# An industry block between the slot rows and their copies, and small work moved along a four-layer graph network

### What is the reference?

```python
x = _layernorm(x + L0(x, H, adj, ...))       # hypergraph attention and an "industry" mean
x = _layernorm(x + L1(x, adj, ...))          # attention with a graph product
x = _layernorm(x + L2(x, adj, ...))          # graph products, per-node weights and bias
x = _layernorm(x + L3(x, 0, params, adj))    # two graph products with weights

def L0(...):
    h = x @ W
    alpha = softmax(where(H.T > 0, leaky_relu(h @ a_node), NEG))     # per hyperedge
    agg = einsum('ben,bnf->bef', alpha, h)
    beta = sigmoid((h @ a_gn)[:, None, :] + (agg @ a_ge)[:, :, None])
    all_he = elu(beta * h + (1 - beta) * agg)
    industry = einsum('nm,bmf->bnf', adj / deg, x @ W_ind)
    se = tanh(elu(agg) @ fcW + fcb) @ av
    g = einsum('bne,benf->bnf', softmax(where(H > 0, se, NEG)), all_he)
    coefs2 = softmax(attn_scores(stack([industry, g])))
    return sum(coefs2 * stack([industry, g]))

def L2(...):
    w = einsum('nd,dkio->nkio', embedding, weight); b = einsum('nd,do->no', embedding, bias)
    return einsum('bnki,nkio->bno', x_g, w) + b
```

### Which lines change?

Industry block 4 moves from behind `gather(1)` to between the slot rows' matmuls and the transposes of their copies. The blocks behind it move up by one, so the slot loop has one fewer. The flags and the closing industry block are issued one slot earlier. The remainder of the last adjacency tile and the test of the nodes' degrees move ahead of the slot loop on VectorE, and one low-bits sum on ScalarE. The branch for unfit nodes is taken before the last slot is finished and not after it. The `keep_clock` matmuls are distributed anew, the bias product is split over two places, the residual of the first layer is formed by two VectorE instructions in place of GpSimd and VectorE ones, and in the third layer TensorE folds tiles 5 and 7.

```diff
...
                 ins.then_inc(sm_sum, 1)
+                industry([4])
                 pe.wait_ge(sm_A, 1)
...
                 gather(1)
-                industry([4, 5])
+                industry([5, 6])
...
-                between = {0: lambda: industry([6]), 1: lambda: industry([7]), 6: flags, 7: industry_low}
+                between = {0: lambda: industry([7]), 5: flags, 6: industry_low}
...
-                keep_clock(3, 2)
+                keep_clock(6, 2)
...
                     for t in tiles(h):
                         ins = pe.matmul(PS[:, 7, t:t + 1], TN[h][:, tile(t % HT)], wt(W_AV, 1), start=True, stop=True)
-                    if h == 0:
-                        keep_clock(1, 6)
-                ins.then_inc(sc2_ready, 1)
-
+                        if t == NT - 1:
+                            ins.then_inc(sc2_ready, 1)
+                        elif t < NT - 2:
+                            keep_clock(1, 6)
+
+                def bias_part(q, bank):
+                    for t in (2 * q, 2 * q + 1):
+                        ins = pe.matmul(PS[:, bank, t * F:(t + 1) * F], EMBT[:, tile(t)], BIAS[:, :], start=True, stop=True)
+                    ins.then_inc(bo_ready, 1)
+
+                keep_clock(4, 4)
                 pe.wait_ge(emb_in, 32)
-                for q in range(PIECES):
-                    for t in (2 * q, 2 * q + 1):
-                        ins = pe.matmul(PS[:, 6, t * F:(t + 1) * F], EMBT[:, tile(t)], BIAS[:, :], start=True, stop=True)
-                    if q == PIECES - 1:
-                        ins.then_inc(bo_ready, 1)
-                    keep_clock(3, 4)
+                bias_part(0, 6)
+                keep_clock(3, 4)
+                bias_part(1, 6)
+                keep_clock(3, 4)
                 pe.wait_ge(ln_var, L_0 + 1)
-                keep_clock(3, 4)
+                keep_clock(4, 4)
...
-                keep_clock(8, 2)
+                keep_clock(5, 2)
+                bias_part(2, 3)
+                keep_clock(2, 2)
+                bias_part(3, 3)
...
+                def folded_here(t, bank):
+
+                    pe.wait_ge(pr_done, t + 1)
+                    if t < NT - 1:
+                        pe.wait_ge(ya_done, t + 1)
+                    pe.matmul(PS[:, bank, 0:F], ident, X3[:, t, :], start=True, stop=False)
+                    for d in range(D):
+                        ins = pe.matmul(PS[:, bank, 0:F], ident, PR[t][:, d * F:(d + 1) * F], start=False, stop=(d == D - 1))
+                    ins.then_inc(y_folded, 1)
+
 
                 pe.wait_ge(pr_done, 5)
                 pe.wait_ge(ya_done, 5)
-                keep_clock(4, 5)
-                pe.wait_ge(pr_done, NT)
-                keep_clock(5, 5)
-                pe.wait_ge(pr_half, NT)
-                keep_clock(5, 5)
-                pe.wait_ge(x3_sum, NT)
-                keep_clock(5, 5)
+                pe.wait_ge(pool_step, 1)
+                folded_here(5, 5)
+                folded_here(7, 6)
+                keep_clock(5, 1)
                 pe.wait_ge(ln_var, L_2 + 1)
-                keep_clock(6, 5)
+                keep_clock(4, 1)
...
                 round_adj(4)
+                rest_of(1)
                 act.wait_ge(sm_sum, 1)
...
-                between = {0: lambda: rest_of(2), 1: rest_of, 2: rest_of, 3: rest_of, 4: rest_of, 6: flags, 7: industry_high}
+                between = {0: rest_of, 1: rest_of, 2: rest_of, 3: rest_of, 4: rest_of, 6: flags, 7: industry_high}
...
-                pool.wait_ge(ig_ready, 1)
-                pool.tensor_scalar(BO[:, :, :], BO[:, :, :], 0.5, None, ALU.mult).then_inc(ig_ready, 1)
-                pool.wait_ge(ig_ready, 2)
-                pool.wait_ge(xg_ready, 1)
-                pool.tensor_tensor(XN[:, :, :], XN[:, :, :], BO[:, :, :], ALU.add).then_inc(xg_ready, 1)
...
+                last_low(0)
                 dve.wait_ge(sm_sum, 1)
                 dve.tensor_copy(SMR[:, half(1)], PS[0:RANKS, 3, :]).then_inc(sm_D, 1)
-                dve.wait_ge(deg_ready, 1)
-                link(dve, dve.tensor_reduce(DEGN[:, :], HNAT[:, :, :], AX.X, ALU.add))
+                last_low(1)
...
-                between = {0: coefficients, 2: last_low, 3: unfit, 5: rest_largest, 8: industry_nodes}
+                between = {0: coefficients, 5: rest_largest, 8: industry_nodes}
...
-                dve.wait_ge(ig_ready, 2)
-                dve.wait_ge(xg_ready, 2)
-                for h in range(2):
-                    g = slice(h * HT, (h + 1) * HT)
-                    ins = dve.tensor_tensor(X1[:, g, :], BO[:, g, :], over_features(KAP[:, g]), ALU.mult)
-                link(dve, ins)
-                for h in range(2):
-                    g = slice(h * HT, (h + 1) * HT)
-                    ins = dve.tensor_tensor(X1[:, g, :], X1[:, g, :], XN[:, g, :], ALU.add)
-                link(dve, ins)
+
+                dve.wait_ge(ig_ready, 1)
+                link(dve, dve.scalar_tensor_tensor(X1[:, :, :], over_features(KAP[:, :]), 1.0, BO[:, :, :], ALU.add, ALU.mult))
+                dve.wait_ge(xg_ready, 1)
+                link(dve, dve.scalar_tensor_tensor(X1[:, :, :], X1[:, :, :], 0.5, XN[:, :, :], ALU.mult, ALU.add))
...
-                    if t:
+                    if t and t != 6 and t != 7:
                         folded(t - 1)
-                folded(NT - 1)
-                y = PR[NT - 1]
-                dve.wait_ge(pr_half, NT)
+                folded(6)
+                y = PR[6]
+                dve.wait_ge(pr_half, 6)
...
+                dve.wait_ge(y_folded, 1)
+                link(dve, dve.tensor_copy(X3[:, 5, :], PS[:, 5, 0:F]))
...
+                dve.wait_ge(y_folded, 2)
+                link(dve, dve.tensor_copy(X3[:, 7, :], PS[:, 6, 0:F]))
+                normalise_in_pieces(dve, X3, L_2, Z3, S_N, (7,))
...
```

More of the change, by code:

```diff
@@ L363, in program @@
             "bt_sum", "bt_done", "lc_ready", "lc_done", "cc_ready"))
-        ga_ready, m_done, z_done, e_done, b_done, w_ready, acc_done, gn_out, g_ready = (sem(s) for s in (
-            "ga_ready", "m_done", "z_done", "e_done", "b_done", "w_ready", "acc_done", "gn_out", "g_ready"))
+        ga_ready, m_done, z_done, e_done, b_done, w_ready, acc_done, last_step, g_ready = (sem(s) for s in (
+            "ga_ready", "m_done", "z_done", "e_done", "b_done", "w_ready", "acc_done", "last_step", "g_ready"))
         idr_ready, adj_high, adj_low, rest_seen, rest_max, rest_sum, rest_ready = (sem(s) for s in (
@@ L379, in program @@
             "pool_step", "w02_ready", "wh_ready", "wl_ready", "b01_ready", "a1n_ready", "b2_ready", "r2_high", "b2_low", "y_ready", "pr_done", "pr_half"))
-        ya_done, x3_sum, z3_ready, z4_ready, a2_high, a2_low = (sem(s) for s in (
-            "ya_done", "x3_sum", "z3_ready", "z4_ready", "a2_high", "a2_low"))
+        ya_done, y_folded, x3_sum, z3_ready, z4_ready, a2_high, a2_low = (sem(s) for s in (
+            "ya_done", "y_folded", "x3_sum", "z3_ready", "z4_ready", "a2_high", "a2_low"))
         spread_sum, feat_A, feat_D, high, low, turned, turned_A, turned_D, normed = (sem(s) for s in (
@@ L554, in industry_low @@
                 def industry_low():
-                    pe.wait_ge(adj_low, 1)
+                    pe.wait_ge(adj_low, 2)
                     pe.wait_ge(many_ready, 1)
@@ L618, in _ @@
                         between[j]()
-                keep_clock(3, 2)
+                keep_clock(6, 2)
                 with pe.If(many[0] > 0):
-                    pe.wait_ge(gn_out, 1)
+                    pe.wait_ge(z_done, SLOTS)
                     pe.wait_ge(gen_z, 1)
@@ L742, in _ @@
                         ins.then_inc(a1n_ready, 1)
+                pe.wait_ge(bo_out, 2)
                 for t in range(NT):
@@ L953, in _ @@
                 act.activation(X1T[:, half(0)], PS[:, 2, :], ACT.Copy).then_inc(turned_A, 1)
-                act.wait_ge(bo_ready, 1)
+                act.wait_ge(bo_ready, 2)
                 act.activation(IIR[:, :], CN[:, C_II:C_II + P], ACT.Copy)
-                act.activation(BO[:, :, :], nodes(PS[:, 6, :]), ACT.Copy).then_inc(bo_out, 1)
+                act.activation(BO[:, 0:HT, :], nodes(PS[:, 6, :])[:, 0:HT, :], ACT.Copy).then_inc(bo_out, 1)
                 for h in range(2):
@@ L982, in _ @@
                 load_sqrt(act)
+                act.wait_ge(bo_ready, 4)
+                act.activation(BO[:, HT:NT, :], nodes(PS[:, 3, :])[:, HT:NT, :], ACT.Copy).then_inc(bo_out, 1)
                 norm_deviation(act, L_1)
@@ L1097, in _ @@
                 pool.wait_ge(low, S_Z + PIECES)
-                pool.wait_ge(bo_out, 1)
+                pool.wait_ge(bo_out, 2)
                 pool.tensor_tensor(X3[:, :, :], X2[:, :, :], BO[:, :, :], ALU.add).then_inc(pool_step, 1)
@@ L1101, in _ @@
                 pool.wait_ge(pool_step, n)
-                for t in range(NT - 1):
+                for t in range(5):
                     pool.wait_ge(pr_half, t + 1)
@@ L1177, in _, with last_low @@
```

(51 more changed lines are left out.)

### What did one profiled run look like?

One profiled execution on the slowest core, in us unless ns is written; L12 is line 12 of the kernel. 1 busy time (PEld: TensorE's weight loads), 2 busy tenths in 40 slices (PEclk: granted clock), 3 DMA queues, 4 the chain that ended last, 5 costly groups with the idle time before them and its releaser, 6 DMA issues.

```text
span 179.0 us, 2232 instructions; the slowest of 8 cores (171.2 to 179.0 us)
## 1 busy us (share of the span) xinstructions
PE 154.9 (87%) x749; PEld 113.1 (63%) x749; DVE 109.3 (61%) x277; ACT 78.7 (44%) x180; POOL 41.4 (23%) x59
## 2 busy tenths in 40 slices
PE   7999998999998639999969997779998999489940
PEld 5567866997775325767747332448886887358840
DVE  0099686776485666681178564382663878983184
ACT  2128775963133306521386775422454777012200
POOL 0042000222232449000001767302000254500000
PEclk9999999555599999955999999999999999999995
DMA  6999910000000007100000000000000000000001
GB/s 133 222 352 342 328 57 0 5 0 0 0 2 0 4 5 290 65 0 2 0 0 0 4 0 0 2 0 4 0 0 0 5 0 0 0 2 4 0 0 59
DMA packets 2880, 8.44 MB, mean 47 GB/s; under 512 B 352, under 2 KB 736, under 8 KB 2864
## 3 DMA queue, kind: packets, MB, share of 16 engines
q1 hardware_dynamic: 2576, 7.81, 13.7%
q10 hardware_dynamic: 288, 0.43, 1.1%
HBM read 7.97 MB, written 0.26 MB: 46 GB/s over the span
## 4 chain that ended last, share of the span: by engine, by line
PE 69%; DVE 16%; ACT 5%; issue 5%; POOL 2%; DVEq 0%; ACTq 0%; POOLq 0%
PE PS L412 11%; PE PS L781 5%; PE PS L543 5%; PE PS L470 5%; PE PS L466 4%; PE PS L527 4%; PE PS L708 3%; PE PS L606 3%; PE PS L697 3%; PE PS L592 2%; PE PS L698 2%; PE PS L785 2%; PE PS L524 2%; PE PS L660 2%; PE PS L788 2%
## 5 line engine op out<-in xcount | busy, mean ns | idle before, releaser
L466 PE MATMUL PS<-ADJH,ONR 128*128 128x512 f32 x70 | 23.0, 461 | 3.8 <-DVE arena L1410 1.6
L466 PEld LDWEIGHTS PS<-ADJH,ONR 128*128 128x128 f32 x70 | 13.7, 211 | 9.6 <-DVE arena L1410 2.0
L1051 POOL TENSOR_TENSOR arena<-arena,CC 128x512 f32<-128x512 f32 x8 | 8.4, 1046 | 32.5 <-DVE arena L1205 24.1
L1015 ACT ACTIVATE arena<-PS,WT 128x64 f32<-128x64 f32 x56 | 12.2, 329 | 5.2 <-PE PS L788 5.2
L1348 DVE TENSOR_REDUCE NMX<-PS 128x1 f32<-128x1024 f32 x8 | 9.7, 1224 | 5.5 <-PE PS L698 5.5
L527 PE MATMUL PS<-TG,OH 128*128 128x128 f32 x72 | 12.4, 304 | 0.0
L543 PE MATMUL PS<-XWHL,ADJH 128*128 128x130 f32 x63 | 11.8, 347 | 0.6 <-ACT ADJH L854 0.4
L527 PEld LDWEIGHTS PS<-TG,OH 128*128 128x128 f32 x72 | 12.2, 238 | 0.0
L606 PE MATMUL PS<-arena,CN 128*128 128x512 f32 x16 | 10.5, 741 | 1.7 <-POOL arena L1051 1.7
L543 PEld LDWEIGHTS PS<-XWHL,ADJH 128*128 128x128 f32 x63 | 10.5, 250 | 2.0 <-issue 1.0
L974 ACT ACTIVATE arena<-PS,NMX 128x1024 f32<-128x1024 f32 x8 | 8.9, 1116 | 6.2 <-DVE NMX L1348 6.2
(11 more groups left out here) (259 smaller groups left out, 336.7 us busy)
## 6 DMA issues: line engine op xcount, KB each, us to landing
RAW<-in_adj_tr SPq DMA_DIRECT2D x8, 512.0 KB, 12.4
arena<-in_l_weights SPq DMA_DIRECT2D x1, 1536.0 KB, 7.8
arena<-in_h_tr SPq DMA_DIRECT2D x2, 256.0 KB, 8.1
WT<-in_weights SPq DMA_DIRECT2D x1, 386.0 KB, 9.5
CN<-in_consts ACTq DMA_DIRECT2D x1, 257.0 KB, 6.6
arena<-in_x_tr SPq DMA_DIRECT2D x1, 256.0 KB, 4.7
HNAT<-in_h_nat SPq DMA_DIRECT2D x1, 256.0 KB, 8.0
XN<-in_x_nat SPq DMA_DIRECT2D x1, 256.0 KB, 16.3
```

The source lines that it names most:

```text
L466: pe.matmul(PS[:, bank, :], ONR[:, :], ADJH[:, 0, 0:HALF], start=True, stop=True)
L1015: ins = act.activation(PR[t][:, HALF + d * F:HALF + (d + 1) * F], PS[:, YPAIR[t % len(YPAIR)][1], d * F:(d + 1) * F], ACT.Copy, scale=wt(W ...
```

### How long did it take before?

| | us |
|---|---|
| median of 3 runs (lowest to highest) | 182.44 (180.96 to 184.51) |
| the profiled execution | 180.8 |
| its span on the slowest core (core 4) | 179.0 |
| TensorE busy | 154.9 (87%) |
| VectorE busy | 109.3 (61%) |
| ScalarE busy | 78.7 (44%) |
| GpSimd busy | 41.4 (23%) |
| TensorE's part of the chain that ended last | 69% |
| VectorE's part of it | 16% |

### What happened to the run time?

New time over old: 0.923, so faster.

The changed kernel takes 167.99 us (median of 4, 167.07 to 173.77) against 182.11 us before (180.96 to 184.51): a ratio of 0.923, 95% interval 0.911 to 0.934. The profiled execution took 167.79 us, with a span of 165.9 us on core 6, the slowest. Every ratio leaves out executions over 1.5% above the fastest of their kernel, and those in which one die's cores are slow together. In the execution of 173.77 us one core took 172.0 us at a clock of 0.951 and the seven others 164.2 to 165.9; it has no trace.

The account below looks back on a forecast made before the run. The prediction took TensorE, at its granted clock, to carry most of the chain of waits. From core 4: 179.0 - 6.4 - 3 - 2 - 1 = 166.6 us of span, with 1.8 us 168.4; likeliest 172.0, range 166.5 to 178.5.

Parts of the forecast that it names:

- the early fall of the clock: Slot loop, core 4: industry block in TensorE's idle time holds the clock to about 48 us, 6.4 us gained.
- the flags' 2: Slot loop: flags one slot earlier take about 2 us off GpSimd's wait of 3.26 us on the chain.
- The step on the first norm: Before the second layer: spacers between the score matmuls hold the clock, at most 5 us, 3 taken after about 1 us delay.
- The fused residual: First layer's residual: nothing counted on.
- two stretches at half clock: Core 4: one after the slot rows' copy, priced 6.4 us; one behind the eight narrow score matmuls, 3 us taken.
- The fold: End of the third layer: last tile's fold leaves VectorE, copies come instead, 1 us gained.
- The hedge: Slowest of eight cores: one clock drop surviving on one core gives 3 to 6 us back, so likeliest 172.0 us.

### Why was the prediction right in its time and wrong in some of its terms?

The prediction named 172.0 us with a range of 166.5 to 178.5 and a sum of 168.4 us; 168.0 us was measured, a ratio of 0.923 (0.911 to 0.934). That the sum came so near is partly luck, as its errors cancel. Of the 13.1 us that the slowest core's span lost, the early fall of the clock gave 6.9 (6.4 were counted), the first norm with its scores 4.3 (for 3), and the rest of the slot loop with its end 5.4 (for the flags' 2). The end of the third layer took 1.7 back, where 1 was to be won, and the start with its short fall and two smaller differences took 1.8 that nobody had counted.

**The main cause is TensorE's clock in the slot loop.** Before, TensorE idled 0.68 us while the slot rows were copied. The gap is in the trace of all eight cores. On three of them the granted clock then fell from 2.4 to 1.2 GHz at about 31 us, for 10 to 17 us, and the slowest core's slot loop took 28.0 us where an undisturbed core's took 21.1. The prediction priced this at 6.4 us, the difference of two cores' spans; the loops differ by 6.9. It is shown from both sides: the industry block put into the wait of the old kernel, and nothing else, took the median from 182.3 to 177.0 us and left no core at half clock there; taking it out of the new kernel brought 174.9 us, with half clock for 13.7 us on three cores and none on five.

That three of eight cores fall, in one execution of one program, is why one undisturbed core shows what the slowest can gain and doesn't say how often it will. The Trainium skill, in TensorE: Matmul & The Clock Gate (Part 1, What's actually happening), says that the window in which activity is judged runs freely and isn't restarted by the kernel. By that rule the same gap would count on one core and not on another, and the traces agree so far: the gap is on all eight, the fall on 3 of 8 cores before and on 3 of 8 with the wait reopened. Where a window begins they don't show.

**The step on the first norm had the right place and only part of the reason.** The prediction held that spacers at half clock ended last there, with vector work already done, and that spacers between the narrow score matmuls would hold the clock, for 3 us net. The stage got 4.9 us shorter and the scores 0.6 us longer, 4.3 us net, and VectorE's last remainder now releases the products. The first half is therefore right. The second is right only in part: without those spacers four of eight cores kept full clock all the same, four fell for 6.8 or 10.2 us, and the median stayed at 168.4 us. The spacers delay the scores by 1.2 us and insure against the fall; in the median the two came out even. And not all of the gain is the clock's: on a core that fell for 10.2 us without them, as long as before, the stage took 11.2 us and not 12.8. Of the four groups of bias matmuls that stood on the chain there, up to 1.04 us each, the change leaves two, which fits. That the four spacers behind the scores and the fewer narrow bias matmuls hold the clock on the other four cores wasn't tried. The fused residual gave at most 0.2 us: from the tanh to the remainder's start VectorE takes 5.8 us on a core of before and 5.6 us after.

**The flags were taken too small.** The prediction took 2 us off a wait of 3.26 us of GpSimd. With the flags put back one slot, the loop and its end grew by 3.1 us on a core whose clock held, and seven cores fell to half clock at its end as well: 172.2 us, measured on another chip. A wait that lets TensorE idle was priced as a wait alone. The prediction's two stretches at half clock were those of core 4; five other cores had one of 3.4 us at the loop's end as well, and it is gone.

**A term was missing: VectorE's work in the loop.** The remainder and the tests moved ahead of the loop had no price in the prediction. Put back, they lengthen the loop by 1.7 us and its end by 0.2; the kernel took 170.6 us, and part of that is the fall near 22 us, which cost its slowest core more. With the clock restored VectorE paces part of the loop, so the remainder's 1.8 us and the 0.6 us of the tests' first step stand on the chain.

**The fold had the wrong sign.** The prediction counted 1 us of gain at the end of the third layer, from what leaves VectorE. It left out what comes to TensorE: 17 matmuls a tile, 3.8 us each fold, one behind the other, and the norm waits for both. The stage got 1.7 us longer; with the folds back on VectorE and GpSimd the kernel takes 165.9 us in place of 168.0.

**The hedge was too large for the median, though one execution came near it.** The likeliest time was set 3.6 us above the sum for a fall that might survive on one core. In the trace the falls in the slot loop and before the second layer were absent on all eight; a short one at 22 us was on three cores, and the slowest core's start took 1.4 us more. But one of the four executions took 173.8 us, with one core at 172.0 us and a clock of 0.951, 6 us or more behind the others. It has no trace, so whether that was such a fall, and where, stays open.

Left open: why the clock falls at 22 us on some cores (it does so on three also where only the block was moved, an edit that comes later), and whether the branch taken before the last slot adds to the shorter end of the loop; with the flags late 6.4 of the old 6.9 us of that stage come back, so about 0.5 us is left for it.

### What carries over to other kernels?

Read the granted clock of every core before pricing anything: a gap of two thirds of a microsecond in TensorE's work cost up to 7 us later, and only on some cores. Work that is already there and already ready is the best filler for such a gap: here the moved block cost nothing, as loops whose clock held took 21.1 us with and without the move, while the added spacers delayed the scores by 1.2 us. When work moves from one engine to another, add up the new engine's time on the chain before counting what the old one saves.

### What did the runs show of the hardware?

The length of a fall isn't tied to the length of its gap: behind the same idle 0.7 us TensorE stayed at 1.2 GHz for 10.2 us on two cores and 17.1 on one of the kernel before, and for 13.7 on three of the changed kernel with its idle wait opened again, although the rows show it busy 2.00 of every 2.00 us all the while. The slot loop became 3.6, 6.9 and 6.4 us longer by these falls, in that order. A fall of 3.4 us between 20 and 27 us is on 17 of the 64 cores of the eight traces; their first sum in the slot loop begins at 33.2 us on average, and at 31.5 us on the 47 others, so it costs about 1.7 us.

A matmul of 64 float32 columns against a float32 identity isn't small: each shows as two records, and 16 of them, 32 records, take 3.57 us of the chain, 0.22 us a product, while the spacers of 512 rounded columns take 1.13 us for four (0.28 us each) in one place and 1.16 us for five (0.23) in another.
